# Macaron block on one core: pad rows written from ScalarE's queue, x loaded by batch, constants made earlier, later attention starts, one more check

**Trace summary.** One profiled execution on the slowest core, in us unless ns is written; L12 is line 12 of the kernel. 1 busy time (PEld: TensorE's weight loads), 2 busy tenths in 40 slices (PEclk: granted clock), 3 DMA queues, 4 the chain that ended last, 5 costly groups with the idle time before them and its releaser, 6 DMA issues.

```text
span 364.3 us, 7787 instructions
## 1 busy us (share of the span) xinstructions
PE 277.9 (76%) x2241; PEld 264.1 (72%) x2241; DVE 146.8 (40%) x647; ACT 137.8 (38%) x369; POOL 159.1 (44%) x196
## 2 busy tenths in 40 slices
PE   0851059949999999979782668979997399999950
PEld 0640049949999999879672457969997399999940
DVE  7786005311222254645862290437562022222252
ACT  3830023414444445655440323444533044444420
POOL 4577405763333344432377437242776033333330
PEclk9999999999999999999997657989999699999995
DMA  6961376556676678443013444423644476676763
GB/s 219 406 270 60 110 232 246 184 195 230 222 264 235 225 268 279 146 164 110 9 45 109 162 151 142 160 98 134 224 133 155 162 255 235 231 250 237 242 194 101
DMA packets 42873, 68.27 MB, mean 187 GB/s; under 512 B 5553, under 2 KB 28465, under 8 KB 42705
## 3 DMA queue, kind: packets, MB, share of 16 engines
q1 hardware_dynamic: 38416, 58.65, 46.4%
q0 software_dynamic: 4416, 9.12, 7.6%
HBM read 16.79 MB, written 12.15 MB: 79 GB/s over the span
## 4 chain that ended last, share of the span: by engine, by line
PE 48%; SPq 13%; issue 12%; POOL 11%; DVE 7%; DMA 5%; ACT 4%; ACTq 0%; POOLq 0%; DVEq 0%
PE bank L1226 26%; PE bank L1236 12%; POOL sorted_rows L493 8%; SPq L401 3%; SPq L392 2%; SPq L406 2%; PE bank L1277 2%; SPq L393 2%; ACT xrow L596 2%; SPq L420 2%; DMA Y<-results 2%; PE bank L1208 2%; SPq L421 2%; POOL results L500 1%; POOL rstd L486 1%
## 5 line engine op out<-in xcount | busy, mean ns | idle before, releaser
L1226 PE MATMUL bank<-xT,w 128*128 128x128 f32 x1184 | 154.4, 286 | 0.9 <-ACT xT L583 0.6
L1226 PEld LDWEIGHTS bank<-xT,w 128*128 128x128 f32 x1184 | 147.3, 202 | 2.0 <-ACT xT L583 1.3
L500 POOL DMA_INDIRECT results<-y,xg x74 | 72.2, 975 | 113.2 <-ACT y L652 107.6
L925 DVE TENSOR_TENSOR hT<-bank,silu 128x512 f32<-128x512 f32 x74 | 50.9, 688 | 137.0 <-PE bank L1226 137.0
L1236 PE MATMUL bank<-w_sb,hT 128*128 x592 | 80.4, 280 | 0.7 <-ACT y L652 0.7
L493 POOL DMA_INDIRECT sorted_rows<-xrow,slot x64 | 61.9, 967 | 34.2 <-issue 17.6
L1236 PEld LDWEIGHTS bank<-w_sb,hT 128*128 128x128 f32 x592 | 73.9, 196 | 1.4 <-issue 0.8
L583 ACT ACTIVATE silu<-bank 128x512 f32<-128x512 f32 x74 | 44.2, 597 | 45.2 <-PE bank L1226 44.6
L1208 PE MATMUL bank<-ident,xg 128*128 128x128 f32 x74 | 21.6, 292 | 32.0 <-DMA xg<-sorted_rows 32.0
L583 ACT ACTIVATE xT<-bank 128x128 f32<-128x128 f32 x74 | 20.4, 276 | 67.1 <-PE bank L1208 67.1
L652 ACT ACTIVATE y<-bank,xg 128x128 f32<-128x128 f32 x74 | 27.1, 367 | 38.7 <-PE bank L1236 38.7
(11 more groups left out here) (134 smaller groups left out, 228.6 us busy)
## 6 DMA issues: line engine op xcount, KB each, us to landing
w<-w_all SPq DMA_DIRECT2D x74, 512.0 KB, 3.2
xg<-sorted_rows SPq DMA_DIRECT2D x74, 65.0 KB, 2.2
w_all<-w_in SPq DMA_DIRECT2D x2, 2048.0 KB, 12.5
Y<-results SPq DMA_DIRECT2D x16, 256.0 KB, 2.9
w_sb<-w_in SPq DMA_DIRECT2D x1, 2048.0 KB, 19.5
results<-y,xg POOLq DMA_INDIRECT x74, 2.4
sorted_rows<-pad_rows SPq DMA_DIRECT2D x16, 65.0 KB
X<-x_in SPq DMA_DIRECT2D x4, 256.0 KB, 4.1
```

What stands on the lines that cost most here:

```text
L500: g.indirect_dma_start(out=results[f], out_offset=bass.IndirectOffsetOnAxis(ap=xg[f][:, s, C:C + 1].bitcast(I32), axis=0), in_=y[f][:, s, ...
L925: v.tensor_tensor(hT[:, c % PR, :], up_ps[:], silu[:, c % PR, :], ALU.mult).then_inc(hT_ready[f], 1)
L1226: last = mm(ps[:, cols], w13[f][:, c % WR, i, cols], xT[:, c % PR, :], start=True, stop=True)
```

**Starting point.**

| | before |
|---|---|
| time, median of 3 runs | 368.85 us (365.76 to 371.23) |
| time of the profiled execution | 366.04 us |
| its span | 364.3 us |
| TensorE (PE) busy | 277.9 us, 76% |
| GpSimd (POOL) busy | 159.1 us, 44% |
| VectorE (DVE) busy | 146.8 us, 40% |
| ScalarE (ACT) busy | 137.8 us, 38% |
| chain of waits, by engine | PE 48%, SyncE's sequencer (SPq) 13%, issue 12%, POOL 11%, DVE 7%, DMA 5% |

**Reference program.**

```python
def _L0_ffn_ref(hidden_states, gate_w, w1, w2, w3):        # E = 8, F = 512, H = 128
    x = hidden_states.reshape(-1, Hv)                      # 2048 tokens of 128
    scores = x @ gate_w.T
    mult1, mult2, idx = _sparse_mixer_top2(scores, JITTER_EPS)
    out = jnp.zeros_like(x)
    for e in range(E):
        w_tok = mult1 * (idx[:, 0] == e) + mult2 * (idx[:, 1] == e)
        h = jax.nn.silu(x @ w1[e].T) * (x @ w3[e].T)
        out = out + w_tok[:, None] * (h @ w2[e].T)
    return out.reshape(Bv, Sv, Hv)

# _L0_attn_ref: q, k, v from x @ W_qkv; relu on q and k; per head
# out = (v k) q / (sum k) q; then @ W_proj + b_proj; inside a batch of 256 tokens

x = L0_attn_x                                              # (8, 256, 128)
x = x + 0.5 * _L0_ffn_ref(_layernorm(x), ...)
x = x + _L0_attn_ref(_layernorm(x), ...)
x = x + 0.5 * _L0_ffn_ref(_layernorm(x), ...)
```

**Modification.**

`x` is loaded in eight pieces (one a batch) instead of four, and VectorE takes all their statistics ahead of the first routing. GpSimd writes the pads' indices (`iota` into `pad_rows`) ahead of its first scatters, not behind those of five batches. SyncE waits for that at half step 8, not before its first tile load. The sixteen pad blocks are written from ScalarE's queue, one a half step, instead of from SyncE's, eight in a row. The starts of batches 5, 6 and 7 are moved back by 2, 2 and 3 half steps. In the second layer batches 5 and 6 are routed each by itself, and there is a check after batch 6 of 8 as well (m = 6). SyncE reads a tile's address right behind its expert.

```diff
-NL = 4
+NL = NB
-GROUPS = ((1, 2, 2, 3), (2, 1, 2, 2, 1))
+GROUPS = ((1, 2, 2, 3), (2, 1, 2, 1, 1, 1))
-CHECKS = tuple(tuple((m, full_after(m)) for m in ms) for ms in ((3, 4, 5), (3, 5, 7)))
+CHECKS = tuple(tuple((m, full_after(m)) for m in ms) for ms in ((3, 4, 5), (3, 5, 6, 7)))
-START = (56, 59, 62, 66, 72, 78, 86, 94)
+START = (56, 59, 62, 66, 72, 80, 88, 97)
...
-            sp.wait_ge(consts_ready, 3)
-            for f in range(2):
-                sp.dma_start(sorted_rows[f][E * REG:XROWS, :].rearrange("(n p) r -> p n r", p=P),
-                             pad_rows[:, E:E + SPARE, :]).then_inc(pads_written, 16)
-
-            def write_pads(f):
-                sp.wait_ge(pad_tab_ready, f + 1)
-                for e in range(E):
-                    first = nc.sync.value_load(pad_tab[0:1, f, e:e + 1], min_val=0, max_val=E * REG - P)
-                    sp.dma_start(sorted_rows[f][bass.ds(first, P), :], pad_rows[:, e, :]).then_inc(pads_written, 16)
+
+            def spare_pads():
+                sp.wait_ge(consts_ready, 3)
+                for f in range(2):
+                    sp.dma_start(sorted_rows[f][E * REG:XROWS, :].rearrange("(n p) r -> p n r", p=P),
+                                 pad_rows[:, E:E + SPARE, :]).then_inc(pads_written, 16)
 
             def load_tile(f, c):
...
                 e = nc.sync.value_load(tile_tab[0:1, f, 0, c:c + 1], min_val=0, max_val=E - 1)
+                at = nc.sync.value_load(tile_tab[0:1, f, 1, c:c + 1], min_val=0, max_val=XROWS - P)
...
-                at = nc.sync.value_load(tile_tab[0:1, f, 1, c:c + 1], min_val=0, max_val=XROWS - P)
...
-            weave(step, ((lambda: write_pads(0), 15),),
-                  (lambda b: load_results(0, b), -4), (lambda b: write_pads(1) if b == NB - 1 else None, 19))
+            weave(step, ((spare_pads, 8),), (lambda b: load_results(0, b), -4))
...
-            for n in range(NL - 1):
+            for n in range(3):
                 load_rstd(n)
...
-            load_rstd(NL - 1)
+            for n in range(3, NL):
+                load_rstd(n)
...
+            pool.wait_ge(pads_cleared, 1)
+            g.iota(pad_rows[:, :, C:C + 1].bitcast(I32), [[P, E + SPARE], [0, 1]], base=K * T,
+                   channel_multiplier=1).then_inc(consts_ready, 1)
             for b in range(NB - WOVEN):
                 for j in range(TPB):
                     scatter(0, b, j)
-            pool.wait_ge(pads_cleared, 1)
-            g.iota(pad_rows[:, :, C:C + 1].bitcast(I32), [[P, E + SPARE], [0, 1]], base=K * T,
-                   channel_multiplier=1).then_inc(consts_ready, 1)
...
-            weave(step, ((lambda: routing_tanh(NB - 1, 0), 6),),
+            def write_pad(f, e):
+
+                if e == 0:
+                    act.wait_ge(pad_tab_ready, f + 1)
+                    act.wait_ge(pads_cleared, 1)
+                    act.wait_ge(consts_ready, 3)
+                first = nc.scalar.value_load(pad_tab[0:1, f, e:e + 1], min_val=0, max_val=E * REG - P)
+                nc.scalar.dma_start(sorted_rows[f][bass.ds(first, P), :], pad_rows[:, e, :]).then_inc(pads_written, 16)
+
+            rest = [(lambda: routing_tanh(NB - 1, 0), 6)]
+            for e in range(E):
+                rest += [(lambda e=e: write_pad(0, e), 14 + e), (lambda e=e: write_pad(1, e), START[NB - 1] + 17 + e)]
+            weave(step, rest,
...
-            load_stats(0)
-            load_stats(1)
-            load_shift(0)
-            load_stats(2)
-            load_shift(1)
+            for n in range(NL):
+                load_stats(n)
+                if n:
+                    load_shift(n - 1)
+            load_shift(NL - 1)
             route_top(0, 0)
             route_choose(0, 0)
-            load_stats(3)
-            load_shift(2)
             route_count(0, 0)
             place_rows(0, 0)
             place_sums(0, 0)
             slot_rows(0, 0)
-            load_shift(3)
```

**Forecast.** TensorE paces the tile stages but stands still behind a queue at three places. From 368.9 us, minus 11 for the start and 6.9 for the pads, with 0 between the layers: 351 us, range 344 to 360.

**Outcome.** The edit saved 5.6% of the run time.

| | before | after |
|---|---|---|
| time, median of 4 runs | 370.02 us (365.76 to 371.23) | 349.18 us (347.67 to 353.31) |
| time of the profiled execution | 366.04 us | 349.09 us |
| span of the profiled execution | 364.3 us | 347.2 us |
| PE busy | 277.9 us | 276.1 us |

After against before is 0.9443, 95% interval 0.9338 to 0.9547: faster by 5.6%. TensorE is busy for nearly the same time in both, so what changed is how long it stands still.

What follows compares the result with a forecast made beforehand.

Steps and rivals of the forecast that it cites:

- The start: Before the first tile: SyncE's wait for the pads' constants holds TensorE's start; 12.3 us won, less 1.3: 11 us.
- the last scatter needed: At the start: with the constants ahead, this scatter lands at about 34.2 us (an estimate) and the first tile read follows.
- the 1.3 us taken off: At the start: a deduction for all statistics ahead of the first routing and the pads' iota ahead of the scatters.
- The pads: SyncE's row of eight pad writes in each layer: both rows leave SyncE, 3.4 + 3.5 = 6.9 us gained.
- given back: 1.5 us lost in each layer, for ScalarE's sixteen issues of 1.0 us beside its silus and tile 13 meeting its scatters.
- The second wait: Second layer's row of pad writes, 8.25 us on SyncE: TensorE idle 6.5 of 40 us, of which 5 counted.
- Between the layers: Later starts and smaller groups only reorder GpSimd's scatters and small powers: 0 us, within 3 either way.

**Why the prediction was right, and which of its steps missed.**

The prediction said 351 us, and 349.18 us was measured. It was right that TensorE stood still behind SyncE's queue at the start and at the two rows of pads. That the total came so near is in part luck: the pads, and perhaps the later starts, brought more than it said, and a line that it gave no price took 9.6 us back. "Alone" below means the kernel before with that part of the change only; the "lead" is how much earlier than in before a tile starts, by the traces.

- **The start.** It said that TensorE's first tile waits for the pads' constants, made behind eight scatters that it doesn't need, and that 11 us would be won. In the trace the tile starts at 35.21 instead of 49.67 us. With that part alone the kernel took 358.6 us against 369.14, 10.5 us less. The mechanism and the size were right, though two terms inside it missed. The prediction let the last scatter needed land at about 34.2 us; the tile read behind it went out at 32.92. And the 1.3 us taken off for the statistics ahead of the first routing did not show: that scatter was issued at 30.38, where it had been at 30.94. So the start came 14.5 us earlier (13.0 with the constants alone). With the constants alone 2.6 us of that were gone by tile 8: 1.9 up to tile 7, where the spare pads (those behind the eight experts' regions) now stand between two tile reads in SyncE's order, and 0.7 at tile 8, behind the row of pads.
- **The pads.** It said that SyncE's two rows of eight pad writes cost 4.9 and 5 us of waits, less 1.5 us in each layer that would be given back on ScalarE and at tile 13: 6.9 us. With the pads alone on ScalarE's queue the kernel took 354.74 us against 369.14, 14.4 us less, so this term was sized at half. Three things were off. The second wait was 6.46 us, of which the prediction counted 5. The price was more than the wait: after the first one, in which TensorE did nothing for 4.8 us, its granted clock in the next 4.5 us was 0.62, and behind the second, in the next 4.7 us, 0.58, which mixes its two levels of 1.2 and 2.4 GHz. `down`, eight matmul records, took 1.80 instead of 0.89 us behind the first wait, and `gate` and `up`, sixteen records, 2.38 instead of 1.79, which is 1.5 us more. The Trainium skill, "TensorE: Matmul & The Clock Gate", "What's actually happening", says that the engine's clock falls to half when it has been idle and comes back when it has been busy; these rows agree. And next to nothing was given back: ScalarE's issues fell into its idle time, the lead stayed within 0.01 us beside the first layer's issues and fell by 0.65 us beside the second's, and tile 13 did not wait. By the trace the first layer's pads brought 6.8 us (the lead from -0.09 at tile 7 to 6.71 at tile 12), the second's 8.6 (from 4.57 at tile 15 to 13.14 at tile 17).
- **Between the layers.** It said 0, within 3 us either way, for the later starts of the last three batches, the smaller routing groups and the added check. With these alone the kernel took 364.93 us against 369.14, 4.2 us less, with an interval of 2.3 to 6.3 that doesn't tell whether this lies beyond the 3. In its trace hardly any of it comes between the layers (the lead goes from -1.92 to -0.81); 2.7 us come since SyncE's second row of pads stands two tiles later. That row is no longer on SyncE in the changed kernel, which instead gains 3.7 us between the layers (a lead of 9.07 to 12.78). No part alone shows this, and its cause stays open.
- **The step that was missing.** The diff has a line that the prediction gave no price: SyncE's load of a tile's address moved up behind the load of its expert. It lengthens SyncE's step for a tile from 2.65 to 3.05 us, beyond TensorE's 2.79 us a tile. In the changed kernel it costs 9.6 us (349.18 us, and 339.63 with the line put back), and in the kernel before, alone, 14.5 us (384.99 against 370.47). A step that is 0.14 us shorter than its consumer's has no room for 0.4 us more, and the chain of waits of before, with 13% on SyncE's sequencer, was a sign to look there.

The main cause of the faster time is that SyncE's single queue no longer holds up tile reads for pads: for their constants (10.5 us alone) and for their sixteen writes (14.4 us alone), against 9.6 us that the moved address load takes back. The Trainium skill, "DMA: Bandwidth & Descriptors", "Issuing engines are not separate DMA queues", says that starting DMAs on several engines saves only the sequencer's time to start them, which it calls usually small beside the DMA itself. The traces agree with the first half; one pad write took about 1.0 us of SyncE (eight in 8.25 us), where a tile's read of the same 65 KB landed 2.2 us after its issue, so this time was not small here, with eight in a row in front of a tile's read.

**What to carry to other kernels.**

Look at the queue that feeds the busiest engine as a stage of its own: write down the time of one step of its sequencer, register loads and issues together, beside the consumer's step, and price every line of a diff that touches it, even one that only changes the order. Work that nobody needs soon (pads, constants) belongs behind or beside that queue, one item a step, never in a row in front of it. A wait of a few microseconds on TensorE is to be priced with the slow tile behind it.

**What the runs showed of the hardware.**

The order of two register loads and two DMA issues on SyncE changes their sum: with a load between the issues a step takes 2.65 to 2.66 us, with the loads adjacent and the issues back to back 3.0 to 3.1 us, in both kernels where it was tried. The load behind the two issues takes 0.86 to 0.89 instead of 0.61 us, which is 0.25 to 0.28 us of it; what it waits for, the traces do not show. The Trainium skill, "DMA: Bandwidth & Descriptors", "Latency and other measured facts", has about 600 ns as a floor for `tensor_load`, and TENSOR_LOAD is what the profile calls these register loads; the trace agrees for the load that stands behind a tile's read in the kernel before (0.61 us) but not for the one behind the weights' issue (0.26 us) or behind another load (0.27 us), so 0.6 us is no floor here, and the measurement decides.
